# One kernel, one change: the order of the setup, rest for GpSimd, and 100 products that nobody reads

## The chip, the cores and the metric

The kernel runs on one core of a Trainium2 chip. The metric is device time in microseconds (us). The engines are TensorE (PE, its weight loads PEld), VectorE (DVE), ScalarE (ACT), GpSimd (POOL) and SyncE (SP), which issues all DMAs. TensorE's clock is granted at 1.2 or 2.4 GHz; PEclk is the share of the higher one.

## The reference, cut to what matters

Eight batches of 256 tokens of width 128 go through two residual layers. The first is attention with 16 heads of 64, one shared key and value head, and a bias that a small net computes from the distance; then a mixture of 8 experts plus a shared one. The second is another mixture of experts and a layer norm. Its attention gathers 8 // 16 = 0 tokens a head, so that nothing of it is left but the norm.

```python
xn = ln(x, g_norm)
q = l2norm((xn @ Wq) by head) * q_scale          # 16 heads
k, v = split(xn @ Wkv); k = l2norm([null_k, k]) * k_scale; v = [null_v, v]
h = silu(ln(pos @ w0 + b0, g0)); h = silu(ln(h @ w1 + b1, g1)); bias = (h @ w2 + b2)[i - j]
attn = softmax(where(causal and mask, 8 * q @ k.T + [null_bias, bias], -inf))
x = x + moe0(ln((attn @ v) @ Wout, g_out))
x = x + ln(moe1(x, cond)) * ln_g + ln_b
```

## The kernel before, in words

The program has one hand-written instruction stream for each engine; the order in each is fixed in the code, and semaphores connect them. A stream waits in order: what stands behind a waiting instruction waits too. There is a **setup** and then ten **turns**, `turn(b, has)` for b = 0 to 9, each a loop over 16 heads h. In turn b runs the attention of batch b, the preparation (tokens, queries, keys) of batch b+1, the first mixture of batch b-1 and the second of batch b-2. Turn 0 thus has attention and preparation only, turn 1 also the first mixture from head 6 on.

**TensorE.** In the setup: the transposes and products of the bias net, the transposed tokens, four query rounds `q_round` (128x512 products in three parts of high and low halves, `split3`), the key and value round, transposes of the null key, the null value and the condition, then transposed queries (`q_transposes`), transposed keys (`k_transposes`), and the scores of two pairs of heads (`scores`). In a turn at head h: on odd heads the scores of the pair three heads ahead (LEAD), the tokens' transposes at h = 1, transposed probabilities (`p_transposes`, L465 to L467), query rounds at h = 1, 2, 3 and 5, and on even heads probabilities times values (L479 to L482). In turn 1 the output projection stands at h = 3 (L496), and at h = 6 TensorE waits until all ten pieces of the expert weights have been split in two halves. The bank `bank_m` is used in a fixed order that `m_order` lists; each use has a number, by which `m_full` and `m_free` count.

**VectorE.** In the setup: the net's layer norms (`bias_layer` with work put in between by its three arguments), token statistics (`x_stats`), sums of squares of queries and keys, inverse norms, normalised keys (L1220), the null column of the bias, null key and value columns, then `first_masks(p)`, which adds the mask row of batch 0 to the bias of two heads each (L287, L288), and `score_min`, which adds bias and scores and takes the row minimum (L1126). Masks 4 to 7 are added in turn 0 at h = 0, 2, 4, 6, the statistics of batches 2 to 7 at h = 7. `split_lo` makes the low half of a weight piece (L1105); the last three pieces fall into turn 1 after h = 1, 3 and 5.

**GpSimd.** In the setup: inverse roots (L982), low halves of the first weights, squares (L1003), normalised queries in four groups (`normalise_q`, L1013). In a turn: mask and bias of the next batch (`batch_mask`), which waits for that batch's mask row and for the head's minimum, then squares, normalised queries, and the product of outputs and inverse sums (`scale_o`).

**ScalarE** copies out of the banks, computes tanh and exp, and makes the high half of each weight piece (`split_hi`). **SP** loads the inputs, stores the relative bias when it is ready, loads it back in eight parts of two heads, then loads the `down` weights and the pieces.

The change touches `m_order`, `q_transposes`, `k_transposes`, the turn and setup streams of TensorE, `copy_k`, the setups of ScalarE and GpSimd, `score_min` and the turn and setup of VectorE.

## Time and profile before

| what | us |
|---|---|
| median of three runs | 582.88 (578.31 to 585.02) |
| profiled execution, its own time | 582.63 |
| its span, first to last instruction | 580.8 |
| TensorE busy | 519.2 |
| VectorE busy | 426.6 |
| ScalarE busy | 320.5 |
| GpSimd busy | 258.0 |
| mean PEclk | 0.951 |

The time of an execution holds 1.8 us beside the span. Busy time of TensorE is modelled from pipelined products, so that a busy TensorE need not be one at its peak; the starts of following products tell the rate.

### The profile page before, as it was taken

What the parts mean: (1) busy time and instruction counts of PE and PEld (TensorE: products, weight loads), DVE (VectorE), ACT (ScalarE), POOL (GpSimd) and SP (SyncE); (2) the same over time, 40 slices, a digit from 0 to 9 for tenths busy, and PEclk for the clock granted to TensorE, in tenths of its full rate; (3) what the DMA queues carried; (4) which work ended last, traced back from release to release, by engine and by line L of the source; (5) the groups of instructions that cost most, each with busy time, mean ns of one, the idle gap of its engine ahead of it and who ended that gap; (6) DMA issues with size and microseconds to landing.
All of it is one profiled execution on the core that took longest, in us unless ns stands there. A gap on an engine that the chain in (4) does not pass through costs nothing.

```text
span 580.8 us, 12618 instructions
## 1 busy us (share of the span) xinstructions
PE 519.2 (89%) x4036; PEld 432.6 (74%) x4036; DVE 426.6 (73%) x1746; ACT 320.5 (55%) x1011; POOL 258.0 (44%) x348
## 2 busy tenths in 40 slices
PE   2479779899999999999999999999999889988876
PEld 1346556788878877888788887888788677977865
DVE  4978966497569976787679857986689656755864
ACT  2347785456666574667565756666565645531211
POOL 3619678426571827363744576274718200201000
PEclk9859988699999999999999999999999989999997
DMA  7271240010111011102110120102110211020000
GB/s 205 63 266 39 68 116 23 3 36 3 38 38 38 2 46 40 39 2 47 37 38 1 29 57 3 37 2 47 38 38 2 47 38 38 1 47 0 1 11 10
DMA packets 29921, 23.71 MB, mean 41 GB/s; under 512 B 1752, under 2 KB 27928, under 8 KB 29728
## 3 DMA queue, kind: packets, MB, share of 16 engines
q1 hardware_dynamic: 29856, 22.91, 15.5%
q8 instruction: 33, 0.54, 0.4%
q14 instruction: 32, 0.26, 0.2%
HBM read 21.65 MB, written 1.25 MB: 39 GB/s over the span
## 4 chain that ended last, share of the span: by engine, by line
PE 67%; DVE 18%; issue 8%; ACT 6%; DMA 1%; POOL 0%; DVEq 0%; SPq 0%; POOLq 0%; ACTq 0%
PE bank_d L575 10%; PE bank_s L455 8%; PE bank_m L496 5%; PE bank_g L430 5%; PE bank_pv L479 4%; PE bank_g L431 3%; PE bank_g L432 3%; PE bank_u L430 3%; PE bank_u L432 3%; PE bank_u L431 3%; PE bank_d L604 3%; PE bank_m L444 2%; PE bank_pt L465 2%; DVE prob L1126 2%; PE bank_pt L467 2%
## 5 line engine op out<-in xcount | busy, mean ns | idle before, releaser
L844 ACT ACTIVATE prob<-prob,s_min 128x129 f32<-128x129 f32 (+1 forms) x256 | 114.3, 451 | 32.7 <-DVE s_min L1126 32.5
L287 POOL TENSOR_TENSOR bias_b<-bias_all,mask_row 128x257 f32<-128x257 f32 x112 | 79.6, 711 | 22.5 <-DVE mask_row L1171 22.5
L1126 DVE CUSTOM_DVE_ANT_0 prob<-bank_s,bias_b 128x129 f32<-128x129 f32 (+1 forms) x256 | 80.7, 353 | 8.0 <-issue 6.5
L863 ACT ACTIVATE act_g<-bank_g 128x512 f32<-128x512 f32 x72 | 42.5, 590 | 66.4 <-PE bank_g L432 66.4
L575 PE MATMUL bank_d<-down,hid 128*128 128x128 f32 x576 | 77.5, 277 | 1.2 <-DVE acc L1321 1.2
L853 ACT ACTIVATE probT<-bank_pt 128x384 f32<-128x384 f32 x128 | 62.1, 485 | 29.0 <-PE bank_pt L467 28.2
L455 PE MATMUL bank_s<-kT,qT 64*128 64x129 f32 (+1 forms) x512 | 63.2, 367 | 13.1 <-DVE s_min L1126 6.8
L1020 POOL TENSOR_TENSOR oT<-oT,r_rep 128x1024 f32<-128x1024 f32 x16 | 38.1, 2382 | 78.4 <-DMA r_rep<-bias_by_distance 78.4
L575 PEld LDWEIGHTS bank_d<-down,hid 128*128 128x128 f32 x576 | 69.9, 191 | 3.0 <-DVE acc L1321 2.6
L1013 POOL TENSOR_TENSOR qn<-q_raw,rn 128x512 f32<-128x512 f32 x32 | 34.0, 1065 | 83.1 <-DVE rn L1099 83.0
L1298 DVE SCALAR_TENSOR_TENSOR hid<-act_g,bank_g 128x512 f32<-128x512 f32 x72 | 49.0, 681 | 27.9 <-ACT act_g L863 27.1
L430 PE MATMUL bank_g<-yT_hi,w_hi 128*128 128x256 f32 x184 | 61.9, 336 | 5.9 <-DVE hid L1302 3.3
L1307 DVE TENSOR_TENSOR hid<-hid,bank_u 128x512 f32<-128x512 f32 x96 | 63.8, 664 | 3.3
L455 PEld LDWEIGHTS bank_s<-kT,qT 64*128 64x128 f32 x512 | 35.8, 197 | 25.5 <-issue 15.9
L430 PE MATMUL bank_u<-yT_hi,w_hi 128*128 128x256 f32 x184 | 52.9, 288 | 0.0
L431 PE MATMUL bank_g<-yT_hi,w_lo 128*128 128x256 f32 x184 | 52.7, 286 | 0.0
L431 PE MATMUL bank_u<-yT_hi,w_lo 128*128 128x256 f32 x184 | 52.6, 286 | 0.0
L432 PE MATMUL bank_u<-yT_lo,w_hi 128*128 128x256 f32 x184 | 52.6, 286 | 0.0
L432 PE MATMUL bank_g<-yT_lo,w_hi 128*128 128x256 f32 x184 | 52.5, 286 | 0.0
L288 POOL TENSOR_TENSOR bias_b<-bias_all,mask_row 128x129 f32<-128x129 f32 x112 | 51.6, 460 | 0.0
L430 PEld LDWEIGHTS bank_g<-yT_hi,w_hi 128*128 128x128 f32 x184 | 35.8, 195 | 19.3 <-DVE hid L1298 8.4
L844 ACT ACTIVATION_READ_ACCUMULATOR prob<-prob,s_min 128x1 f32 x256 | 49.2, 192 | 0.0
(225 smaller groups left out, 1364.0 us busy)
## 6 DMA issues: line engine op xcount, KB each, us to landing
r_rep<-bias_by_distance SPq DMA_DIRECT2D x44, 256.0 KB, 4.1
hid<-in_split SPq DMA_DIRECT2D x9, 295.0 KB, 3.0
bias_all<-bias_by_distance SPq DMA_DIRECT2D x8, 256.0 KB, 5.1
down<-in_down SPq DMA_DIRECT2D x1, 1984.0 KB, 10.2
out<-norm SPq DMA_DIRECT2D x8, 128.0 KB, 3.9
x_sb<-in_x SPq DMA_DIRECT2D x1, 768.0 KB, 9.0
bias_b<-in_split SPq DMA_DIRECT2D x1, 584.0 KB, 6.0
oT<-in_rows SPq DMA_DIRECT2D x1, 384.0 KB, 6.6
```

Source lines behind the costliest of these rows:

```text
L287: engine.tensor_tensor(bias_b[:, h, SB1:SB1 + S + 1], bias_all[:, h, :], mask[:, SB1:SB1 + S + 1], ALU.add)
L288: return engine.tensor_tensor(bias_b[:, h, SB0:SB0 + P + 1], bias_all[:, h, P:S + 1], mask[:, SB0:SB0 + P + 1], ALU.add)
L430: nc.tensor.matmul(dst, a_hi, b_hi, start=True, stop=False)
L431: nc.tensor.matmul(dst, a_lo, b_hi, start=False, stop=False)
L432: return nc.tensor.matmul(dst, a_hi, b_lo, start=False, stop=True)
L455: mm = nc.tensor.matmul(bank_s[j][:, at:at + w], q[rows, t * P:(t + 1) * P], kT[rows, at:at + w], start=True, stop=True)
L575: mm = nc.tensor.matmul(bank_d[:, t * D:(t + 1) * D], hid[:, h0:h0 + P], dn("w2", e * HC + c), start=(c == 0), stop=(c == HC - 1))
L844: i = nc.scalar.activation(p[:, at:at + w], p[:, at:at + w], ACT.Exp, scale=-1.0, bias=s_min[:, n % PROBS, t:t + 1], accum_out=s_sum[:, t, ...
L853: nc.scalar.activation(probT[:, h % 4, :], bank_pt[:, 0:3 * P], ACT.Copy).then_inc(pt_copied, 1)
L1126: i = V.tensor_tensor_reduce(out=prob[:, n % PROBS, at:at + w], in0=bank_s[h % 2][:, at:at + w], in1=bias_b[:, h, at:at + w], scale=1.0, s ...
L1298: i = V.scalar_tensor_tensor(out=h, in0=act_g[:, 0:w], scalar=1.0, in1=bank_g[:, 0:w], op0=ALU.add, op1=ALU.mult)
L1307: V.tensor_tensor(h, h, bank_u[:, 0:w], ALU.mult).then_inc(u_read, 1)
```

## The change: what it does

It reorders the setup, adds four waits to GpSimd and 100 products to TensorE, and moves masks and statistics between engines and turns.

- Keys are transposed before the first queries, on `bank_pt` and not on `bank_m`; ScalarE copies them first. The key and value round stands before the second hidden transposes.
- GpSimd squares only after VectorE has scaled the second layer (TANH1_IN); it normalises the first query group after the keys are ready and the others after four heads are masked. It then masks heads 12 to 15 of batch 0 itself, when VectorE has masked the first 12.
- VectorE computes the null key after the net's scaling and not before it, the statistics of batch 1 after the relative bias, the null column before the last sum, and shift of values and tokens of batch 1 after the first four minima. Masks 4 and 5 both stand at h = 0 of turn 0. Of the statistics, batch 2's stay at h = 7 of turn 0, those of batches 3 to 7 go to turn 1 after h = 4; GpSimd's roots are split in the same way, at h = 9 of turns 0 and 1.
- ScalarE copies the third query round before the second tanh.
- `repeat_product(n, dst)` issues n equal 128x512 products of the first query weights with themselves into a bank that nobody reads then: 16 before the keys' transposes, once the relative bias is ready, 8 before the second scores, and 4 at each head of turn 0 and at heads 0 to 2 of turn 1, 24 + 64 + 12 = 100.

```diff
 GROUPS = HEADS // 4
 HALF = HEADS // 2
+LATE = HEADS - 4
 E = 8
...
 LEAD = 3
 PROBS = 6
+FILL = 4
 D_ALL = ["YT", "LOG0"] + [f"D{e}" for e in range(X0)] + ["X1T", "LOG1", "WT", "WB0", "WB1", "DOWN"]
...
 def m_order(has):
-    return [name for name, part in M_ALL if has[part]]
+    names = [name for name, part in M_ALL if has[part]]
+    if not has["att"] and has["pre"]:
+        names.remove("KT")
+        names.insert(names.index("QP0"), "KT")
+    return names
 def m_first(b):
...
 HT0, HW1, HT1, HW2 = range(1, 5)
 TANH0_IN, HS0, HT0_COPIED, TANH1_IN, HS1, HT1_COPIED = range(1, 7)
-NET0_VAR, X0_VAR, NET1_VAR, X1_VAR, X_VAR = range(1, 6)
-NET0_ROOT, X0_ROOT, NET1_ROOT, X1_ROOT, X_ROOT = range(2, 7)
+NET0_VAR, X0_VAR, NET1_VAR, X1_VAR, X2_VAR, X_VAR = range(1, 7)
+NET0_ROOT, X0_ROOT, NET1_ROOT, X1_ROOT, X2_ROOT, X_ROOT = range(2, 8)
 NK_T, NV_T, COND_T0, COND_T1, COND, NULL_OUT = range(1, 7)
-KT_ZEROED, NK_COLUMNS, NV_COPIED, LOGIT, SET = range(1, 6)
+KT_ZEROED, NULL_COLUMN, NK_COLUMNS, NV_COPIED, LOGIT, SET = range(1, 7)
 COND_COPIED0, COND_COPIED1 = range(1, 3)
-set_bank = {"Q0": bank_m, "Q1": bank_g, "Q2": bank_u, "Q3": bank_d, "KV": bank_s[0]}
+set_bank = {"Q0": bank_m, "Q1": bank_g, "Q2": bank_u, "Q3": bank_d, "KV": bank_s[0],
+            "KT": bank_pt}
 @block.sync
...
 def q_transposes(p, bq, b, has):
-    take_m(f"QP{p}", b, has)
+    if b == -1 and p == 0:
+        pe.wait_ge(m_free, m_use("KT", b, has))
+    else:
+        take_m(f"QP{p}", b, has)
     pe.wait_ge(qn_ready, bq * GROUPS + p // 2 + 1)
...
     mm.then_inc(m_full, 1)
 def k_transposes(b, has):
-    take_m("KT", b, has)
+    dst = set_bank["KT"] if b == -1 else bank_m
+    if b != -1:
+        take_m("KT", b, has)
     pe.wait_ge(kn_ready, b + 2)
     for t in range(T):
-        mm = nc.tensor.transpose(bank_m[:, t * P:(t + 1) * P], kn[:, t, :], ident)
+        mm = nc.tensor.transpose(dst[:, t * P:(t + 1) * P], kn[:, t, :], ident)
     mm.then_inc(m_full, 1)
...
 if moe and 6 < h < 6 + X0:
     gate_up(h - 6, m)
+if b == 0 or (b == 1 and h < 3):
+    if (b, h) == (0, 0):
+        pe.wait_ge(set_act, COND_COPIED1)
+    repeat_product(FILL, bank_g)
 if att and (b, h) != (0, 0):
...
             if h == 8:
                 null_output()
+def repeat_product(n, dst):
+    for _ in range(n):
+        nc.tensor.matmul(dst[:], hi("wq", 0, P), hi("wq", 0, 512), start=True, stop=True)
 def cond_logits():
...
 q_round(2, -1, first)
 q_round(3, -1, first)
+kv_round(-1, first)
 hidden_transposes(1)
-kv_round(-1, first)
 pe.wait_ge(net_dve, HT1_COPIED)
...
         mm = nc.tensor.transpose(dst[0:DH, i * P:(i + 1) * P], row("cond")[:, b0:b0 + DH], ident)
     mm.then_inc(set_pe, 1)
+pe.wait_ge(rel_ready, 1)
+repeat_product(4 * FILL, bank_pv)
+k_transposes(-1, first)
 q_transposes(0, 0, -1, first)
-k_transposes(-1, first)
 pe.wait_ge(set_dve, NK_COLUMNS)
-scores(0, 0, m_use("KT", -1, first))
+scores(0, 0, m_use("QP0", -1, first))
 q_transposes(1, 0, -1, first)
+repeat_product(2 * FILL, bank_pv)
 scores(1, 0, m_use("QP1", -1, first))
...
 wait(act, s_full, (b + 1) * HEADS)
 copy_m("KT", b, has, kT[:, SB1:SB1 + S], kscale[:, 0:1])
-nc.scalar.activation(kT[:, SB0:SB0 + P], bank_m[:, 0:P], ACT.Copy,
+from_bank = set_bank["KT"] if b == -1 else bank_m
+nc.scalar.activation(kT[:, SB0:SB0 + P], from_bank[:, 0:P], ACT.Copy,
                      scale=kscale[:, 0:1]).then_inc(m_free, 1)
...
 copy_q_round(0, -1, first)
 copy_q_round(1, -1, first)
+copy_q_round(2, -1, first)
 net_tanh(1)
-copy_q_round(2, -1, first)
 copy_q_round(3, -1, first)
...
                          src[0:DH, :].rearrange("p (b n) -> p b n", b=4), ACT.Copy).then_inc(set_act, 1)
 act.wait_ge(set_dve, KT_ZEROED)
+copy_k(-1, first)
 copy_q(0, 0, -1, first)
-copy_k(-1, first)
 copy_q(1, 0, -1, first)
...
 if has["att"] and h == 11:
     scale_o(0, b)
-if isinstance(b, int) and b == 0 and h == 9:
+if b == 0 and h == 9:
+    pool.wait_ge(set_var, X2_VAR)
+    inverse_root(x_rstd[:, 2 * T:3 * T], x_var[:, 2 * T:3 * T]).then_inc(set_root, 1)
+if b == 1 and h == 9:
     pool.wait_ge(set_var, X_VAR)
-    inverse_root(x_rstd[:, 2 * T:B * T], x_var[:, 2 * T:B * T]).then_inc(set_root, 1)
+    inverse_root(x_rstd[:, 3 * T:B * T], x_var[:, 3 * T:B * T]).then_inc(set_root, 1)
 if has["pre"]:
...
 pool.wait_ge(set_var, NET1_VAR)
 inverse_root(y_rstd[:], y_var[:]).then_inc(set_root, 1)
+pool.wait_ge(net_dve, TANH1_IN)
 for k in range(QROUNDS):
     square(k, -1, first)
-    if k == 1:
-        pool.wait_ge(set_var, X1_VAR)
-        inverse_root(x_rstd[:, T:2 * T], x_var[:, T:2 * T]).then_inc(set_root, 1)
-for g in range(GROUPS):
+pool.wait_ge(set_var, X1_VAR)
+inverse_root(x_rstd[:, T:2 * T], x_var[:, T:2 * T]).then_inc(set_root, 1)
+pool.wait_ge(kn_ready, 1)
+normalise_q(0, -1, first)
+pool.wait_ge(first_bias, 4)
+for g in range(1, GROUPS):
     normalise_q(g, -1, first)
+pool.wait_ge(first_bias, LATE)
+for h in range(LATE, HEADS):
+    if h % 2 == 0:
+        pool.wait_ge(bias_loaded[h // 2], 16)
+    mask_bias(nc.gpsimd, h, 0).then_inc(late_bias, 1)
 for b in range(B + 2):
...
 n = b * HEADS + h
 dve.wait_ge(s_full, n + 1)
-if b == 0:
+if b == 0 and h < LATE:
     dve.wait_ge(first_bias, h + 1)
+elif b == 0:
+    dve.wait_ge(late_bias, h - LATE + 1)
 else:
...
             split_lo(piece_at(b, h - 1))
         if isinstance(b, int) and b == 0:
-            if h in (0, 2, 4, 6):
-                first_masks(HALF // 2 + h // 2)
+            if h == 0:
+                first_masks(4)
+                first_masks(5)
             if h == 7:
-                x_stats(2 * T, B * T)
+                dve.wait_ge(ld_x, 16)
+                x_stats(2 * T, 3 * T)
             if h == 10:
-                dve.wait_ge(set_root, X_ROOT)
+                dve.wait_ge(set_root, X2_ROOT)
                 dve.wait_ge(set_pe, COND)
                 dve.wait_ge(set_pe, NULL_OUT)
                 V.tensor_copy(null_out[:], bank_u[:, 0:D]).then_inc(set_dve, 1)
+        if b == 1 and h == 4:
+            x_stats(3 * T, B * T)
+        if b == 1 and h == HEADS - 1:
+            dve.wait_ge(set_root, X_ROOT)
 def bias_layer(layer, after_var, after_gain, after_hidden):
...
     V.tensor_scalar(kscale[:], kscale[:], -SCALE_QK, None, ALU.mult)
     chain.link(V.tensor_reduce(ss[:, NSUM - 1:NSUM], nk_sq[:, 0:DH], AX, ALU.add))
-def mask_and_key():
-    null_key()
+def null_column():
+    dve.wait_ge(ld_krows, 16)
+    null = krow("null_bias")
+    V.scalar_tensor_tensor(out=bias_all[:, :, S], in0=null, scalar=-2.0, in1=null, op0=ALU.mult,
+                           op1=ALU.add).then_inc(set_dve, 1)
+def mask_of_first():
     dve.wait_ge(ld_mask, 16)
...
 bias_layer(0, first_stats, first_tokens, lambda: None)
 x_low(-1)
-bias_layer(1, mask_and_key, second_stats, lambda: sum_squares(0, -1))
+bias_layer(1, mask_of_first, null_key, lambda: sum_squares(0, -1))
 sum_squares(1, -1)
-sum_squares(2, -1)
 dve.wait_ge(net_pe, HW2)
 V.tensor_scalar(rel[:, 0:S], bank_pv[0:HEADS, 0:S], col("b2", HEADS), -1.0, ALU.add,
                 ALU.mult).then_inc(rel_ready, 1)
+second_stats()
+sum_squares(2, -1)
 sum_squares(3, -1)
+null_column()
 sum_squares(4, -1)
 inverse_norms_end()
 normalise_k()
-dve.wait_ge(ld_krows, 16)
-null = krow("null_bias")
-V.scalar_tensor_tensor(out=bias_all[:, :, S], in0=null, scalar=-2.0, in1=null, op0=ALU.mult, op1=ALU.add)
 chain.link(V.tensor_tensor(nk_scale, kscale[:], rn[:, NSUM - 1:NSUM], ALU.mult))
     i = V.tensor_scalar(kT[:, at:at + 1], bank_s[1][:, 0:1], nk_scale, None, ALU.mult)
 i.then_inc(set_dve, 1)
-dve.wait_ge(ld_krows, 16)
-shift_values(0)
 dve.wait_ge(set_pe, NV_T)
 V.tensor_copy(nv_rep, bank_d[:, 0:P]).then_inc(set_dve, 1)
-dve.wait_ge(set_root, X1_ROOT)
-normalise_x(0)
 dve.wait_ge(head_lo, 2)
+dve.wait_ge(mask_ready, 1)
 first_masks(0)
...
 score_min(2, 0)
 score_min(3, 0)
+shift_values(0)
+dve.wait_ge(set_root, X1_ROOT)
+normalise_x(0)
 first_masks(3)
-dve.wait_ge(ld_x, 16)
 for b in range(B + 2):
```

## Rows read from the trace of the kernel before

**Rows 1.** The page's first part: busy us, share of the span, instructions.
```profile
PE 519.2 (89%) x4036; PEld 432.6 (74%) x4036; DVE 426.6 (73%) x1746; ACT 320.5 (55%) x1011; POOL 258.0 (44%) x348
```

**Rows 2.** Table by stretch: us, busy of PE, PEld, DVE, ACT, POOL, PEclk, DMA, GB/s.
```profile
41.69:86.78 45.09, 36.81 (x249) 25.07 (x249) 36.74 (x151) 34.51 (x115) 34.16 (x44) 0.87 0.28 72
86.78:92.15 5.37, 5.26 (x26) 3.11 (x26) 4.15 (x12) 3.41 (x12) 4.74 (x5) 0.68 0.06 10
104.42:114.30 9.88, 9.88 (x47) 7.99 (x47) 3.19 (x17) 3.74 (x13) 4.36 (x8) 0.50 0.01 2
114.30:580.80 466.50, 438.80 (x3570) 376.86 (x3568) 344.59 (x1416) 257.36 (x815) 189.44 (x258) 0.98 0.11 27
29.67:41.69 12.02, 8.74 (x39) 5.27 (x39) 8.85 (x45) 6.01 (x22) 0.16 (x1) 0.50 0.81 311
25.50:26.00 0.50, 0.00 (x0) 0.00 (x0) 0.47 (x2) 0.00 (x0) 0.42 (x1) 0.69 0.94 190
```

**Rows 3.** Timeline of PE: start us, us, line, operation, tiles, [idle before, releaser].
```profile
15.65 0.40 PE L430 MATMUL bank_u<-w_hi,xnT_hi 128*128 128x512 f32 x1
...
16.82 0.40 PE L432 MATMUL bank_d<-w_lo,xnT_hi 128*128 128x512 f32 x1
...
41.69 0.80 PE L430 MATMUL bank_m<-w_hi,xnT_hi 128*128 128x512 f32 x1 [0.44 <-DVE xnT_lo L1191]
...
86.78 0.52 PE L430 MATMUL bank_m<-w_hi,xnT_hi 128*128 128x512 f32 x1 [1.69 <-DVE xnT_lo L1191]
...
104.42 0.48 PE L465 MATMUL bank_pt<-mats,prob 128*128 128x128 f32 x1 [1.25 <-DVE w_lo L1105]
```

**Rows 4.** Waits of PE from 41.6 to 86.9 us: total, times, longest.
```profile
PE bank_m L430 <- DVE xnT_lo L1191: 2.1, 2, 1.7
PE bank_s L455 <- DVE s_min L1126: 1.9, 1, 1.9
PE bank_pt L465 <- ACT probT L853: 1.9, 3, 0.9
PE bank_pv L479 <- ACT oT L806: 1.0, 1, 1.0
PE bank_m L430 <- ACT qT L791: 0.6, 1, 0.6
PE bank_m L531 <- ACT qT L791: 0.5, 1, 0.5
PE bank_m L430 <- ACT q_raw L791: 0.4, 1, 0.4
```

**Rows 5.** Timeline of DVE, setup, turn 0 and turn 1.
```profile
14.62 0.15 DVE L1525 TENSOR_TENSOR kscale<-cols 128x1 f32<-128x1 f32 x1
...
15.33 1.47 DVE L1171 SCALAR_TENSOR_TENSOR mask_row<-mask_u,big 128x256 f32<-128x256 uint8 x2
...
18.48 0.48 DVE L1503 BATCH_NORM_STATS2 x_stat<-x_sb 128x6 f32<-128x128 f32 x2
...
22.19 0.46 DVE L1551 TENSOR_SCALAR prob<-bank_pv,cols 16x256 f32<-16x256 f32 x1
...
25.53 1.34 DVE L1220 TENSOR_TENSOR kn<-kv_raw,rn 128x128 f32<-128x128 f32 x2
...
30.16 0.41 DVE L287 TENSOR_TENSOR bias_b<-bias_all,mask_row 128x257 f32<-128x257 f32 x1
...
32.33 0.28 DVE L1126 CUSTOM_DVE_ANT_0 prob<-bank_s,bias_b 128x129 f32<-128x129 f32 x1
...
42.12 0.62 DVE L1171 SCALAR_TENSOR_TENSOR mask_row<-mask_u,big 128x256 f32<-128x256 uint8 x2
...
61.40 2.41 DVE L1503 BATCH_NORM_STATS2 x_stat<-x_sb 128x6 f32<-128x128 f32 x12
63.84 0.91 DVE L1506 BATCH_NORM_AGGREGATE x_mv<-x_stat 128x2 f32<-128x6 f32 x12
...
100.79 0.26 DVE L1134 RECIPROCAL r_sum<-s_sum 128x16 f32<-128x16 f32 x1 [0.42 <-ACT prob L844]
```

More of the change, by code:

```diff
@@ L316, in build @@
         kn_ready, val_ready = sem("kn_ready"), sem("val_ready")
-        batch_bias, mask_ready, first_bias = sem("batch_bias"), sem("mask_ready"), sem("first_bias")
+        batch_bias, mask_ready = sem("batch_bias"), sem("mask_ready")
+        first_bias, late_bias = sem("first_bias"), sem("late_bias")
         s_full, s_read, p_ready = sem("s_full"), sem("s_read"), sem("p_ready")
```

## The prediction

> **What bounds the kernel now.** I read the page first: TensorE shows busy for 519.2 of 580.8 us, the other engines far less [rows 1]. Then the table by stretch [rows 2], cut where the change ends: from 114.30 us on TensorE is busy for 438.8 of 466.5 us at a clock of 0.98. Nothing there is edited, so what the front gains or loses is handed on to the end. The question is when TensorE gets through head 6 of turn 1, where it now resumes at 104.42 us [rows 3].
>
> The front has four stretches. In the setup TensorE waits for others, and VectorE is the busy one: the first query rounds run from before 15.65 to 17 us, but the first real round of turn 0 starts at 41.69 [rows 3]. Turn 0 (41.69 to 86.78) takes 45.1 us, with TensorE busy for 36.8 at a mean clock of 0.87 [rows 2] and waits that add up to 8.4 us [rows 4]. Turn 1 up to the output projection (86.78 to 92.15) runs at 0.68, and the 9.88 us from head 6 on at 0.50, which is 1.2 GHz, though TensorE is busy for all of it [rows 2]. The granted clock falls where the engine had stood still: in the half microsecond from 25.50 on, with no product in it, it comes to 0.69, and from 29.67 to 41.69 it is 0.50 [rows 2]; the rounds at 86.78 and the transposes at 104.42 follow waits of 1.69 and 1.25 us [rows 3].
>
> **Setup, on VectorE.** The two mask rows take 1.47 us at 15.33, beside GpSimd's squares, but 0.62 at 42.12, where GpSimd does nothing [rows 5]. GpSimd now squares only after VectorE's net scaling, so they save 0.85 us; the scaling right behind them is of the same kind, and I take 0.75 for it (0 to 0.85). The null key (14.62 to 15.33) leaves the path to the relative bias, 0.7 us, and so do the statistics of batch 1, which begin at 18.48: 0.9 us, for their 0.48 and two short steps [rows 5]. Against these 3.2 us the squares start later, their first two sums are awaited, and the second layer's gating product may be the slow one instead: 0.6 to 1.2. So the relative bias is ready 2.0 to 2.6 us before the present 22.65 us (22.19 plus 0.46 [rows 5]). Its store and the eight bias loads leave SP in the same order and as much earlier; the first mask add, at 30.16, comes so late after VectorE's other work that I count them as hidden. If that cover were gone, the loads would still be 2 us earlier than now.
>
> The inverse norms have the same sums and the statistics in front of them, so they start only 0 to 0.8 us earlier. Normalising the keys takes 1.34 us at 25.53, beside GpSimd's first query group [rows 5]; GpSimd now waits for it, which leaves about 0.55: keys 0.8 to 1.6 us earlier. The price of that wait is queued behind it on GpSimd: the first query group starts between 0.3 earlier and 0.5 us later than now, groups 1 to 3 wait for four masked heads, then four late masked heads come. GpSimd is busy for 0.16 us between 29.67 and 41.69 [rows 2], so all this has room; were it late, heads 12 to 15 would wait for it, ten heads on. The shift of the values and the normalising of batch 1 move behind the first scores, and with the null column done earlier the first mask add moves from 30.16 to between 26.1 and 26.9. At 1.08 us a pair of heads (two pairs from 30.16 to 32.33 [rows 5]) the first score minimum moves from 32.33 to between 28.3 and 29.1. The keys' own bank lets their copy run before the queries are there; the first scores then start near 28 and end with the masks. The key use comes before the first query use in the bank's count on both sides, so no wait is added by it.
>
> **Setup, the products.** Products of 128x512 follow each other every 0.234 us at 2.4 GHz: five steps from 15.65 to 16.82 [rows 3]. The first 16 take 3.8 us from about 21 us on and end before the keys: hidden. At half the clock they would take 7.5 and cost 2 to 3. The 8 in front of the second scores take 1.9 us and start at 28.6 to 29.4, while the minima whose wait they cover end at 29.5 to 30.2: the second scores are about 1.1 us late, 2.5 if the clock falls in the thin 3 us around the first scores.
>
> With two scores of 0.9 us the third minimum starts at 32.2. Then VectorE has that pair (1.1), the shift and batch 1 (0.9, uncontended), three mask pairs where it had two (3.3), and the low half of the tokens (about 0.5): the first round of turn 0 at 38.0; at the good ends 37.2, with the clock down 39.3. I take 38.4, a little for the clock, that is **-3.3 us** (ends -4.5 and -2.4).
>
> **Turn 0.** Each head gets 4 products, and 64 stand between the first rounds of turns 0 and 1: 64 x 0.234 = 15.0 us. What they may replace is 45.1 x (1 - 0.87) = 5.9 us of low clock [rows 2] and waits [rows 4]. The products stand right in the waits for probability copies (1.9), for the output copy (1.0), for the raw queries (0.4) and in 0.9 of the 1.69 before 86.78; the wait for the minima (1.9) goes anyway, since ten of twelve statistics tiles leave turn 0, which have 3.3 us there [rows 5]. The waits for query copies (0.6, 0.5) have no product between their ends and stay. So 6.1 + 5.9 = 12.0 us go and 15.0 come: **+3.0 us**. Bounds: 36.8 us busy, less 5.9, plus 15.0 is 45.9 us of TensorE work, +0.8 with no wait left; with no cover but the clock it is +9.1. ScalarE (34.5) and GpSimd (34.2) are busy for less than that, and VectorE (36.7) loses masks and statistics [rows 2], so the lighter VectorE buys nothing more: the products make TensorE the bound of turn 0. That is the choice on which the forecast hangs.
>
> On that price the Trainium skill can be read otherwise. In "TensorE: Matmul & The Clock Gate", section "Back-to-back issue gap", it says that in a real stream of weight loads and matmuls one with 512 columns costs about 131 ns, and about 216 in isolation. By the first, 64 of them would be an estimated 8.4 us and the forecast 6.6 us lower; this trace's five steps speak for the second.
>
> **Turn 1 to the output projection.** 5.37 x (1 - 0.68) = 1.7 us of low clock go [rows 2], the 4 products of head 2 come (0.9): **-0.8 us** (ends -1.7 and +0.9). The scaled outputs that the projection reads hang on a chain that begins with a transpose at the end of turn 0 and moves along with it.
>
> **Turn 1, heads 3 to 6.** Once the projection is read VectorE works almost without a gap up to the last weight piece (its idle spell before 100.79 is 0.42 us [rows 5]), and TensorE waits 1.25 us for that piece [rows 3]. Into VectorE's queue, after head 4, go ten statistics tiles: twelve take 2.41 and 0.91 us [rows 5], ten 2.8, and 0.1 for the last step: 2.9 us, less the idle 0.42: **+2.5 us** (ends 0, if more of that time proves idle, and +3.3). Behind it in the queue are minima 8 and 9, the output scaling, and the last piece, for which TensorE waits. GpSimd's ten roots at head 9 come while it waits for the norms, and their reader is a turn later. TensorE stands still longer than before, so I leave the 9.88 us at 0.50 as they are.
>
> **Sum.** -3.3 + 3.0 - 0.8 + 2.5 = +1.4 us, on the profiled execution's 582.63 us: **584.0 us**. That execution is 0.25 us under the median of three (582.88). A change under 1%, 5.8 us, cannot be told here from none; the three runs span 6.7 us.
>
> **Rivals.**
> A, slower: the clock falls around the first scores and stays down. For: it was at 0.50 from 29.67 to 41.69, and after head 6 a fully busy TensorE stayed there for 9.9 us [rows 2]. Against: 8 wide products follow at once. TensorE is the bound from 38 us on, so each us at half clock then costs 0.5. A fall near 29 that lasts to 45 costs 0.9 more in the setup and 3.5 in turn 0, a second such fall there 3.5: 584.0 + 8 = 592. It decides from about 10 us of half clock within turn 0. Chance 0.13.
> B: the products keep the clock up beyond head 6, 9.88 x 0.50 = 4.9 us: 579.1. Against: they stop at head 2, and the wait grows. Chance 0.10.
> C: the products overlap and cost less than their step. At 0.131 us it is 6.6 less: 577.4. For: they repeat one weight and one operand, which no row shows; against: the 0.234. Chance 0.06.
> D: the statistics find cover and the setup reaches its good end, -2.5 - 1.2: 580.3. Chance 0.09.
> That the products do not hold the clock at all, so that the change fails at what it says, is A's far end.
>
> **Numbers.** The forecast has 0.62 and its own range 580 to 588 (setup -1.2 to +0.9, turn 0 -2.2 to +3, statistics -2.5 to +0.8, not all at once). The range for 8 in 10 reaches into B, C, D and A: 577 to 589. Faster than 576.8: C 0.04, B 0.03, D 0.03, the forecast 0.02, together 0.12. Slower than 588.7: A 0.10 and the forecast 0.02, 0.12. Within 1%: 0.76.
>
> **What would show it.** First score minimum at 28.3 to 29.1; first round of turn 0 at 38.4; clock 1.00 from there to about 100 us; turn 0 48 us long, with about 2 us of TensorE's waits left; a wait of 3.5 us or so for the last weight piece, head 6 of turn 1 at 105.8; 0.50 for some 10 us after it. Wrong would be a turn 0 of 45 us or less (more idle time than I count), head 6 before 102, a clock of 0.50 inside turn 0, or products closer than 0.234 us.

## The result, and the profile after

The changed kernel takes 584.72 us (median of 20 runs, 580.49 to 589.69), the kernel before 581.84 (20 runs, 575.42 to 585.02). The ratio is 1.0077, with a 95% interval of 1.0049 to 1.0104: slower by 0.8%. Each ratio sets the undisturbed runs of a kernel against those that the kernel before had beside it, so that it need not equal the quotient of two medians in this text.

The profiled execution spans 586.9 us, 6.1 more than that of before, but its time of 588.73 is the second longest of its 20. What it has lost at head 6 of turn 1 is 3.4 us, which lies near the 2.9 between the medians. The first part of its page, to be held against [rows 1]:

```profile
PE 535.5 (91%) x4136; PEld 449.0 (76%) x4136; DVE 425.2 (72%) x1739; ACT 320.3 (55%) x1011; POOL 260.6 (44%) x357
```

TensorE has 100 instructions and 16.3 us more, VectorE a little less work. The table by stretch (columns as in [rows 2]): turn 0, turn 1 to the output projection, heads 3 to 6, the time behind head 6, and the rest.

```profile
38.87:87.88 49.01, 46.11 (x312) 33.82 (x312) 32.18 (x119) 34.65 (x115) 35.27 (x52) 1.00 0.26 66
87.88:92.36 4.48, 4.48 (x29) 3.09 (x29) 3.54 (x12) 3.39 (x12) 3.85 (x5) 1.00 0.02 5
92.36:107.84 15.48, 9.31 (x70) 7.04 (x68) 11.39 (x56) 6.46 (x19) 11.98 (x19) 0.97 0.08 20
107.84:117.50 9.66, 9.66 (x46) 7.96 (x46) 3.01 (x16) 3.74 (x13) 4.45 (x6) 0.51 0.01 3
117.50:586.90 469.40, 442.50 (x3570) 380.23 (x3568) 345.69 (x1417) 257.39 (x815) 189.42 (x258) 0.97 0.11 26
```

Against [rows 2] and [rows 3]: the first query round of turn 0 comes at 38.87 and not at 41.69 (-2.8 us). Turn 0 takes 49.0 us and not 45.1 (+3.9), at a clock of 1.00 and not 0.87, with 9.3 us more busy time. The stretch to the projection is 0.9 shorter, heads 3 to 6 (12.27 us before, from 92.15 to 104.42) 3.2 longer. Head 6 starts 3.4 us late, and behind it TensorE still runs at half clock for most of 9.7 us.

What TensorE still waits for in turn 0 (line of the waits: total, times, longest; before, [rows 4], it was 8.4 us in all):

```profile
PE bank_m L438 <- DVE xnT_lo L1232: 1.1, 2, 0.8
PE bank_pv L490 <- ACT oT L831: 0.7, 1, 0.7
PE bank_m L438 <- ACT qT L816: 0.6, 1, 0.6
PE bank_m L544 <- ACT qT L816: 0.6, 1, 0.6
```

TensorE around the first two pairs of scores and at head 6 (timeline, columns as in [rows 3]):

```profile
21.00 3.90 PE L724 MATMUL bank_pv<-w_hi 128*128 128x512 f32 x16
...
27.66 0.93 PE L466 MATMUL bank_s<-kT,qT 64*128 64x129 f32 x8 [0.56 <-ACT qT L816]
...
28.85 3.51 PE L724 MATMUL bank_pv<-w_hi 128*128 128x512 f32 x8
32.29 0.93 PE L466 MATMUL bank_s<-kT,qT 64*128 64x129 f32 x8
...
107.84 0.48 PE L476 MATMUL bank_pt<-mats,prob 128*128 128x128 f32 x1 [4.43 <-DVE w_lo L1144]
```

Sixteen products take 3.90 us, a step of 0.234 to 0.244. The eight before the second scores take 3.51 us, nearly the 3.9 that sixteen took: there the clock had fallen after the first scores (0.52 from 30 to 32 us).

VectorE in the setup and in turn 1:

```profile
14.85 0.63 DVE L1212 SCALAR_TENSOR_TENSOR mask_row<-mask_u,big 128x256 f32<-128x256 uint8 x2
15.86 0.61 DVE L1532 SCALAR_TENSOR_TENSOR act_g<-act_g,y_mv,y_rstd 128x128 f32<-128x128 f32 x2 [0.39 <-POOL y_rstd L1008]
...
20.04 0.47 DVE L1602 TENSOR_SCALAR prob<-bank_pv,cols 16x256 f32<-16x256 f32 x1
...
24.92 0.49 DVE L1261 TENSOR_TENSOR kn<-kv_raw,rn 128x128 f32<-128x128 f32 x2
...
28.59 0.29 DVE L1167 CUSTOM_DVE_ANT_0 prob<-bank_s,bias_b 128x129 f32<-128x129 f32 x1
...
30.05 1.13 DVE L294 TENSOR_TENSOR bias_b<-bias_all,mask_row 128x129 f32<-128x129 f32 x1
31.11 1.26 DVE L293 TENSOR_TENSOR bias_b<-bias_all,mask_row 128x257 f32<-128x257 f32 x1
...
33.25 0.29 DVE L1167 CUSTOM_DVE_ANT_0 prob<-bank_s,bias_b 128x129 f32<-128x129 f32 x1 [0.68 <-issue]
...
100.51 2.02 DVE L1550 BATCH_NORM_STATS2 x_stat<-x_sb 128x6 f32<-128x128 f32 x10
102.56 0.77 DVE L1553 BATCH_NORM_AGGREGATE x_mv<-x_stat 128x2 f32<-128x6 f32 x10
...
104.18 1.76 DVE L1201 SCALAR_TENSOR_TENSOR yn<-yn,y_mv,y_rstd 128x128 f32<-128x128 f32 x2
...
107.03 0.75 DVE L1144 TENSOR_TENSOR w_lo<-hid,w_hi 128x578 fp32r<-128x578 f32 x1
```

The output scaling and the last weight piece of turn 1 were, in the kernel before:

```profile
101.53 0.99 DVE L1160 SCALAR_TENSOR_TENSOR yn<-yn,y_mv,y_rstd 128x128 f32<-128x128 f32 x2
...
103.61 0.75 DVE L1105 TENSOR_TENSOR w_lo<-hid,w_hi 128x578 fp32r<-128x578 f32 x1
```

The mask rows take 0.63 and not 1.47 us, the keys 0.49 and not 1.34 [rows 5]; `no_rest`, below, tells how much of this is GpSimd's rest. The relative bias ends at 20.51 (22.65 before), the first minimum starts at 28.59 (32.33). In turn 1 the ten statistics tiles fill VectorE from 100.51 to 103.45, and the output scaling behind them takes 1.76 us where it took 0.99; the last piece is split 3.4 us later than before.

### The profile page after: what moved, and what is told of

It is laid out like the page before. It is cut to its first block, busy times and chain, and to the rows that moved or that the text cites. A ratio compares the mean times of both kernels' runs of the same rounds, so it can differ in the third digit from the quotient of the medians.

```text
span 586.9 us, 12822 instructions
## 1 busy us (share of the span) xinstructions
PE 535.5 (91%) x4136; PEld 449.0 (76%) x4136; DVE 425.2 (72%) x1739; ACT 320.3 (55%) x1011; POOL 260.6 (44%) x357
## 3 DMA queue, kind: packets, MB, share of 16 engines
HBM read 21.65 MB, written 1.25 MB: 39 GB/s over the span
## 4 chain that ended last, share of the span: by engine, by line
PE 69%; DVE 16%; issue 7%; ACT 4%; POOL 2%; DMA 1%; DVEq 0%; SPq 0%; POOLq 0%; ACTq 0%
PE bank_d L588 10%; PE bank_s L466 8%; PE bank_g L438 5%; PE bank_m L507 5%; PE bank_pv L490 4%; PE bank_g L439 3%; PE bank_g L440 3%; PE bank_u L438 3%; PE bank_u L440 3%; PE bank_u L439 3%; PE bank_d L617 3%; PE bank_m L455 2%; PE bank_pt L476 2%; PE bank_g L724 2%; PE bank_pt L478 2%
## 5 line engine op out<-in xcount | busy, mean ns | idle before, releaser
L870 ACT ACTIVATE prob<-prob,s_min 128x129 f32<-128x129 f32 (+1 forms) x256 | 114.4, 451 | 32.2 <-DVE s_min L1167 31.9
L293 POOL TENSOR_TENSOR bias_b<-bias_all,mask_row 128x257 f32<-128x257 f32 x116 | 81.6, 704 | 14.9 <-DVE mask_row L1212 8.5
L466 PE MATMUL bank_s<-kT,qT 64*128 64x129 f32 (+1 forms) x512 | 60.7, 356 | 9.7 <-ACT qT L816 5.7
L466 PEld LDWEIGHTS bank_s<-kT,qT 64*128 64x128 f32 x512 | 34.5, 190 | 21.6 <-issue 13.2
## 6 DMA issues: line engine op xcount, KB each, us to landing
bias_b<-in_split SPq DMA_DIRECT2D x1, 584.0 KB, 6.1
```

Of the source, the lines that this page charges most:

```text
L293: engine.tensor_tensor(bias_b[:, h, SB1:SB1 + S + 1], bias_all[:, h, :], mask[:, SB1:SB1 + S + 1], ALU.add)
L466: mm = nc.tensor.matmul(bank_s[j][:, at:at + w], q[rows, t * P:(t + 1) * P], kT[rows, at:at + w], start=True, stop=True)
L870: i = nc.scalar.activation(p[:, at:at + w], p[:, at:at + w], ACT.Exp, scale=-1.0, bias=s_min[:, n % PROBS, t:t + 1], accum_out=s_sum[:, t, ...
```

## The experiments

All kernels but those said to start from the kernel before are edits of the changed kernel. In the tables "first round" is the start of the first query round of turn 0.

### Taking the two large terms away, one at a time and together

`no_turn_products`, without the 76 products of turns 0 and 1:

```diff
-                    if b == 0 or (b == 1 and h < 3):
-                        if (b, h) == (0, 0):
-                            pe.wait_ge(set_act, COND_COPIED1)
-                        repeat_product(FILL, bank_g)
```

> The changed kernel without its 76 products in turns 0 and 1; the 24 of the setup stay. Theory 1 (the products are the work that bounds turn 0): turn 0 shrinks from 49.0 us to 41 to 43 although the clock falls again somewhere in it, head 6 of turn 1 starts 5 to 8 us earlier than the changed kernel's 107.84, and the whole is 5 to 8 us faster than the changed kernel, about 1 to 3 us faster than the kernel before. Theory 2 (the products pay for themselves in the clock): turn 0 takes 47 us or more with a clock near 0.87, and the whole is as slow as the changed kernel or slower.

`stats_turn0`, with the statistics of batches 3 to 7 back at h = 7 of turn 0:

```diff
                             x_stats(2 * T, 3 * T)
+                            x_stats(3 * T, B * T)
...
-                    if b == 1 and h == 4:
-                        x_stats(3 * T, B * T)
```

> The changed kernel with all token statistics back in turn 0, head 7. Theory 1: TensorE is the bound of turn 0, so twelve tiles of statistics there cost it nothing (turn 0 stays within 0.5 us of 49.0), while the wait before head 6 of turn 1 shrinks from 4.43 to about 1.3 us; 3.2 us faster than the changed kernel, still 1 to 2 us slower than before. Theory 2 (VectorE still paces turn 0): turn 0 grows by 2 us or more, and the gain is under 1.5 us.

`both_undone`, both edits:

> The changed kernel without the 76 products of the turns and with all token statistics back in turn 0, so that the new setup order and the lighter masks remain. Theory 1: turn 0 takes 42 to 45 us, as the minima wait for the statistics again, head 6 starts at about 98 to 101, and the whole is 8 us faster than the changed kernel and 3 to 4 us faster than before: the setup's gain alone. Theory 2: no faster than the kernel before, as the setup's gain is eaten by a lower clock.

| kernel | first round | turn 0, clock | head 6 at (wait) | median us (runs) | ratio to before |
|---|---|---|---|---|---|
| before | 41.69 | 45.09, 0.87 | 104.42 (1.25) | 581.84 (20) | 1 |
| changed | 38.87 | 49.01, 1.00 | 107.84 (4.43) | 584.72 (20) | 1.0077 (1.0049 to 1.0104) |
| no_turn_products | 37.85 | 43.26, 0.94 | 101.85 (5.06) | 581.92 (12) | 0.9987 (0.9948 to 1.0026) |
| stats_turn0 | 38.69 | 48.94, 1.00 | 105.59 (2.42) | 582.85 (12) | 1.0027 (0.9988 to 1.0065) |
| both_undone | 37.77 | 43.18, 0.95 | 97.56 (1.31) | 578.34 (6) | 0.9855 (0.9792 to 0.9919) |

Without the products turn 0 is 5.8 us shorter, although its clock is lower. The whole gained less than the 5 to 8 us that were expected against the changed kernel: 2.8 us by the medians in the table, some 5 us by the ratios. With both undone the rest of the change is faster than the kernel before (by how much, see `both_undone_again`; 0.9855 rests on few runs).

With the statistics back, turn 0 is no longer than in the changed kernel (48.94 to 49.01 us): with the products in it TensorE sets the pace there, and VectorE's 2.8 us of statistics are covered. Head 6 starts 2.2 us earlier, but the wait before it is 2.42 us and not the expected 1.3. Heads 3 to 6 take 13.45 us, 2.0 less than in the changed kernel and still 1.2 more than in the kernel before. The statistics thus account for 2.0 of the 3.2 us. What remains is seen in VectorE's timeline of `stats_turn0`:

```profile
101.53 1.31 DVE L1201 SCALAR_TENSOR_TENSOR yn<-yn,y_mv,y_rstd 128x128 f32<-128x128 f32 x2
...
103.93 1.60 DVE L1144 TENSOR_TENSOR w_lo<-hid,w_hi 128x578 fp32r<-128x578 f32 x1
```

Beside GpSimd's squares and masks the two operations take 1.2 us more than the 0.99 and 0.75 of the kernel before. `before_turn_products`, below, has the same two durations and 13.46 us for this stretch; without products in the turns the stretch takes 12.3 and 12.4 us in the two traces of `both_undone`, and 13.4 in `setup_16` and `order_only`. It depends on where GpSimd stands when VectorE comes to these operations.

### The turn products on the kernel before, and twice as many

`before_turn_products` is the kernel before with nothing but the 76 products (the block above put in at the same place):

> The kernel before with nothing but the 76 products of turns 0 and 1 added. Theory 1 (TensorE bound in turn 0): turn 0 grows from 45.1 to 48 to 50 us although its clock rises from 0.87 to near 1; head 6 starts at 107 to 109 instead of 104.42; 2.5 to 5 us slower than before. Theory 2: same or faster than before, since the 5.9 us of low clock and the waits are worth as much as the products.

It takes 587.6 us (4 runs), ratio 1.0104 (1.005 to 1.0158). Its turn 0, by the table by stretch:

```profile
40.97:89.80 48.83, 46.04 (x314) 33.84 (x312) 36.07 (x151) 34.87 (x115) 34.44 (x44) 1.00 0.26 67
```

That is 3.7 us more than the 45.09 of [rows 2]. The products alone make the kernel slower by 1.0%, or 6 us, where 2.5 to 5 were expected. The trace shows 3.7 of them in turn 0 and 1.2 in heads 3 to 6; 0.9 come back before the projection. Its statistics are all in turn 0, and yet the wait for the minima [rows 4] is gone from it.

`products_doubled`:

```diff
-                        repeat_product(FILL, bank_g)
+                        repeat_product(2 * FILL, bank_g)
```

> The changed kernel with 8 instead of 4 unread products per head in turn 0 and the first three heads of turn 1 (152 instead of 76). Theory 1 (TensorE bounds turn 0 and a product is worth its 0.234 us step there, the clock being at 1.00 already): the 64 further products of turn 0 add 15.0 us, less at most 1 us of the 2.9 us that TensorE still stands there, so turn 0 takes 63 to 64 us instead of 49.0; the 12 of turn 1 add 2.8 us. The median comes to 601 to 603 us, 1.032 to 1.036 of the kernel before. Theory 2 (a chained product costs half of that, and the rest of the 3.9 us that the products added to turn 0 was lost at hand-overs): turn 0 takes 56 to 58 us and the median is 592 to 594. Theory 3 (the products keep the clock up beyond head 6 of turn 1 if there are enough of them): the stretch of low clock behind head 6 goes, which gives back about 4 us of either.

It takes 599.73 us (4 runs), ratio 1.0319 (1.024 to 1.0397). Its turn 0:

```profile
39.53:103.58 64.05, 62.05 (x379) 46.88 (x377) 29.86 (x117) 35.25 (x114) 33.94 (x52) 0.97 0.20 51
```

64 more products lengthen turn 0 by 15.04 us, 0.235 each. This is a net figure: TensorE stands still for 0.9 us less than in the changed kernel, and in the five microseconds from 50 us on its clock is 0.66, which costs an estimated 1.7 us; without both a product comes to 0.22. The turn's length is what the first theory expected (the whole is 1 to 3 us faster than its 601 to 603), and the lower price that rival C rested on does not hold here. That the clock would be at 1.00 throughout does not hold either: it fell to 0.50 in the midst of a TensorE that was busy for all of these five microseconds, behind 1.95 us of sixteen 64x8 products. By the 131 ns that the Trainium skill, "TensorE: Matmul & The Clock Gate", section "Back-to-back issue gap", states for a stream, it would have been an estimated 8.4 us; the trace disagrees. The third theory falls as well: head 6 has the same wait of 4.43 us, and the 12 us behind it have a mean clock of 0.66 (0.61 in the changed kernel).

### What the products replace: the clock of turn 0

`no_products`, without any of the 100 (the statistics still in turn 1):

```diff
-            repeat_product(4 * FILL, bank_pv)
...
-            repeat_product(2 * FILL, bank_pv)
```

> The changed kernel without any of the 100 products. Theory 1: the 16 in front of the keys are hidden and the 8 in front of the second scores cost up to 2.5 us, so without them the first round of turn 0 starts 0 to 2 us earlier than 38.87 if the clock is not decisive; the whole within 2 us of the kernel that drops only the turn products. Theory 2 (the setup products hold the clock for the first scores): scores at half clock from 27 us on, first round of turn 0 at 39.5 or later, and the whole 1 to 3 us slower than with the 24.

`order_only`, as `no_products` with the statistics back in turn 0; of the change only the order, the resting GpSimd and the moved masks stay:

> As both_undone, but also without the 24 products of the setup: of the change only the order, GpSimd's waits, the keys' bank and the moved masks are left. Theory 1: the setup products are worth little; first round of turn 0 between 38 and 40, head 6 at about 98 to 100, whole 3 to 5 us faster than the kernel before, within 2 us of both_undone. Theory 2 (they hold the clock for the start): 2 to 4 us slower than both_undone.

They take 578.88 us (12 runs), ratio 0.9948 (0.9917 to 0.9979), and 577.23 (12 runs), ratio 0.992 (0.988 to 0.9961). Turn 0 of `no_products` in the table by stretch:

```profile
39.66:80.81 41.15, 33.75 (x249) 23.16 (x249) 28.90 (x119) 33.96 (x115) 34.80 (x50) 0.95 0.31 74
```

The same of `order_only`:

```profile
38.63:85.02 46.39, 36.24 (x249) 25.16 (x249) 35.05 (x140) 34.32 (x115) 34.07 (x50) 0.89 0.27 67
```

The first round of `no_products` came at 39.66, as its second theory had it, and its clock was at 0.50 from 38 to 42 us; but the whole was no slower than with the 24 products.

The 5.2 us between the two turns are not the statistics: `stats_in_gap`, below, has the same turn 0 as `no_products` instruction by instruction and took 46.41. The difference sits at one place. In `order_only` TensorE's timeline has

```profile
55.95 0.38 PE L499 MATMUL bank_m<-mats,r_sum 128*16 128x128 f32 x1 [2.80 <-ACT kv_raw L810]
```

and from there to 64 us the clock is 0.50; in `no_products` this wait is not there and the clock stays at 1.00 from 44 us on. Why ScalarE is late in the one the other engines' timelines of `order_only` tell:

```profile
47.33 5.58 DVE L1138 TENSOR_TENSOR w_lo<-hid,w_hi 128x590 fp32r<-128x590 f32 x1
...
54.26 0.40 ACT L864 ACTIVATE prob<-prob,s_min 128x129 f32<-128x129 f32 x1 [2.58 <-DVE s_min L1161]
...
55.53 0.37 ACT L810 ACTIVATE kv_raw<-bank_m 128x256 f32<-128x256 f32 x1
```

The low half of a weight piece holds VectorE for 5.58 us, beside a GpSimd that is busy without a gap up to 52.27. The next minimum waits behind it in VectorE's queue, ScalarE's exp waits for that minimum, the copy `kv_raw` stands behind the exp, and TensorE waits for the copy. In `no_products` the same split is short:

```profile
48.33 1.44 DVE L1138 TENSOR_TENSOR w_lo<-hid,w_hi 128x590 fp32r<-128x590 f32 x1
```

Of the eight traces with the new order and no product in turn 0 six have this stall (a first split of 5.55 to 5.58 us), and in five of them TensorE then waits 1.5 to 2.8 us for `kv_raw`. The two without it have the shortest turns 0, 41.15 and 43.18 us. It is not the whole of the scatter: `no_turn_products` has the stall and takes 43.26. The kernel before has not got it (0.79 us).

These eight traces show turn 0 between 41.2 and 47.8 us long, 44.9 on average, at clocks from 0.82 to 0.95. The four with four products a head show 48.8 to 49.0, at 1.00. Three of these four have the stall of 5.6 us as well, and it costs them nothing. So with four products a head turn 0 holds its clock and loses its scatter, but at the price of its worst case and more: against the average, 15.0 us of products give back 11.

### Products only where TensorE waits

`waits_filled`: `both_undone` with 16 products in turn 1, where its trace has TensorE waiting:

```diff
+                    if b == 1 and h in (1, 5):
+                        repeat_product(6 if h == 1 else 3, bank_g)
                     if pre and h in Q_AT:
...
+                    if b == 1 and h == 5:
+                        repeat_product(2, bank_g)
...
+                        repeat_product(5, bank_g)
                         pe.wait_ge(lo_split, PIECES)
```

> As both_undone (no products in turn 0, statistics back in turn 0), with 16 products put where TensorE stands still in turn 1: 6 before its first query round, 2 before the scores of head 5, 3 before its last round, 5 before the wait for the last weight piece. Theory 1 (a product costs its 0.234 us only where TensorE has work waiting): head 6 starts within 0.6 us of both_undone's 97.56, and where the clock then stays at 1.00 through head 6, as it did in both_undone's profile but not in most of its runs, the median of the runs comes down from 578 to about 574. Theory 2 (products there do not change the clock): median as both_undone, 0.50 after head 6 in most runs.

It takes 578.49 us (12 runs), ratio 0.9938 (0.9906 to 0.997), no better than `both_undone` and far from the expected 574. The wait before head 6 went from 1.31 to 0.22 us and the clock behind it stayed at 1.00, but it did so in the profiled execution of `both_undone` too, behind the 1.31; the kernel before fell to 0.50 behind 1.25 [rows 2, 3]. `both_undone_again` was made for this:

> The kernel of both_undone once more (no products in the turns, the statistics of batches 3 to 7 back in turn 0; the new setup order, the resting GpSimd and the 24 setup products stay). Theory 1 (its gain is the setup's 3 to 4 us at the first query round, and what it showed above that was the chance of few runs and of one profiled execution at a full clock behind head 6): ratio 0.990 to 0.995, like the kernel without any product (0.992). Theory 2 (the 24 setup products give something of their own): ratio 0.983 to 0.989 again, and the clock behind head 6 of turn 1 at 1.00 in the profiled execution.

It takes 580.12 us (12 runs), ratio 0.994 (0.9889 to 0.9991). This time, behind 1.33 us of wait at the same place, the clock was 0.50 for nearly 10 us (0.58 over the 12 us behind it). The 0.9855 of the first six runs was not reached again, and a wait of about 1.3 us may or may not cost the clock here; what decides it the traces do not show.

### The setup: GpSimd's rest, and its 24 products

`no_rest`, without the three waits that make GpSimd rest:

```diff
-            pool.wait_ge(net_dve, TANH1_IN)
...
-            pool.wait_ge(kn_ready, 1)
...
-            pool.wait_ge(first_bias, 4)
```

> The changed kernel without GpSimd's three waits (for the net's scaling, the keys, and the first four masked heads). If resting is what shortened VectorE's setup, the mask rows, the scaling, the gating and the keys are slow again (1.2 to 1.5 us instead of 0.5 to 0.6 each where they meet GpSimd), the first score minimum starts 1.5 to 3 us later than 28.59, and the first round of turn 0 1 to 3 us later than 38.87. If the new order alone did it, both stay within 0.5 us.

One run, 585.61 us, for the trace only; what the rest is worth in the whole it does not tell. VectorE's timeline:

```profile
14.57 0.63 DVE L1209 SCALAR_TENSOR_TENSOR mask_row<-mask_u,big 128x256 f32<-128x256 uint8 x2
15.59 2.25 DVE L1529 SCALAR_TENSOR_TENSOR act_g<-act_g,y_mv,y_rstd 128x128 f32<-128x128 f32 x2 [0.39 <-POOL y_rstd L1008]
...
25.88 1.34 DVE L1258 TENSOR_TENSOR kn<-kv_raw,rn 128x128 f32<-128x128 f32 x2
...
29.32 1.13 DVE L294 TENSOR_TENSOR bias_b<-bias_all,mask_row 128x129 f32<-128x129 f32 x1
...
32.00 0.28 DVE L1164 CUSTOM_DVE_ANT_0 prob<-bank_s,bias_b 128x129 f32<-128x129 f32 x1
```

The mask rows stay at 0.63 us, against the expectation: since the null key no longer stands in front of them they are done before GpSimd's squares begin, and the new order alone made them fast. The net's scaling is what meets the squares now, 2.25 us and not 0.61. The keys take 1.34 us again (0.49 with the rest) and the first minimum starts 3.4 us later than in the changed kernel. Yet the second scores start only 1.1 us later (33.35) and the first query round 1.0 us (39.91): in the changed kernel the 8 products at half clock hold the second scores up, in `no_rest` they ran at full clock (2.10 us). So of the rest's 3.4 us the changed kernel has 1.0 at the first round.

`setup_16`, `both_undone` without the 8 products before the second scores:

```diff
-            repeat_product(2 * FILL, bank_pv)
```

> As both_undone, but of the 24 setup products only the 16 ahead of the key transposes stay; the 8 before the second pair of scores go. Theory 1 (the 8 stand on TensorE's path between the first scores and the first query round, and the 16 hold the clock up for the transposes): the first query round starts 0.3 to 1 us earlier than the 37.8 us of both_undone, ratio 0.985 to 0.99. Theory 2 (VectorE's minima and masks set the first query round, and TensorE would only wait instead): first query round at 37.7 to 38.6 us, ratio as that of both_undone within the measurement.

It takes 578.5 us (12 runs), ratio 0.9983 (0.9943 to 1.0024), first round at 39.56. The second scores follow the first by 2.29 us there and by 4.63 in the changed kernel, so the 8 products do hold them up by 2.3 us. But taking them out brings nothing at the first round: from the first scores to the first query round it is 11.2 us here and in the changed kernel (10.5 and 11.2 in the two traces of `both_undone`), since VectorE is at its masks meanwhile. That its first scores start 1.1 us later than those of `both_undone` comes from ahead of the edit; in the eleven traces with this setup order and GpSimd's rest they started between 27.2 and 28.7 us. Whether the 24 setup products give anything the runs do not settle: with them 0.9855 and 0.994, with 16 of them 0.9983, with none 0.992, and the intervals overlap except the first with the third. The 0.9983 looks worse than it is: the medians of all runs of that time, 578.5 and 582.69, give 0.993.

### Statistics where VectorE has nothing to do

`stats_in_gap`, `no_products` with the ten tiles two heads earlier:

```diff
-                    if b == 1 and h == 4:
+                    if b == 1 and h == 2:
                         x_stats(3 * T, B * T)
```

> The changed kernel without any of the 100 products (as no_products) and with the ten statistics tiles of turn 1 two heads earlier, behind VectorE's work of head 2, where VectorE in no_products stands still for 5.4 us until the output projection is there. Theory 1 (the statistics cost TensorE time only because they stand in VectorE's queue between the projection and the last weight piece): turn 0 stays at 41 to 42 us, projection to head 6 takes 12.3 to 13.5 us instead of 15.5, head 6 of turn 1 comes at 98 to 100 us instead of 101.7, the ratio to the kernel before falls from 0.995 to 0.989 to 0.992. Theory 2 (what is saved before head 6 is given back behind it, in the clock or in later waits, since the kernel with the statistics in turn 0 came to no clearly better time than this one): head 6 as early, but the ratio stays at 0.993 to 0.997.

It takes 576.02 us (12 runs), ratio 0.9925 (0.9893 to 0.9958). VectorE's timeline:

```profile
87.95 2.03 DVE L1544 BATCH_NORM_STATS2 x_stat<-x_sb 128x6 f32<-128x128 f32 x10
90.01 0.77 DVE L1547 BATCH_NORM_AGGREGATE x_mv<-x_stat 128x2 f32<-128x6 f32 x10
...
94.26 0.42 DVE L1176 TENSOR_TENSOR yn<-bank_m,null_out 128x256 f32<-128x256 f32 x1 [3.27 <-PE bank_m L507]
...
100.25 0.82 DVE L1195 SCALAR_TENSOR_TENSOR yn<-yn,y_mv,y_rstd 128x128 f32<-128x128 f32 x2
```

The same work now lies in the spell before the output projection is read, of which 3.27 us are left, and the output scaling takes 0.82 us. From projection to head 6 it is 13.4 us and not 15.5, the wait before head 6 is 2.42 us and not 4.43. Head 6 itself comes at 103.8 and not at the expected 98 to 100, as turn 0 had its dip and its stall in this execution. The ratio lies between the two theories (0.989 to 0.992 and 0.993 to 0.997), and its interval overlaps that of `no_products`: the 2.1 us are shown for the stretch, not for the whole. This kernel and `order_only` beat both the kernel before (by under 1%) and the changed one.

## Why the prediction was right, and where its steps missed

I forecast 584.0 us and "within 1%" as the likeliest case; measured are 584.72 and a ratio of 1.0077. That the times agree to 0.7 us is in part luck: the 582.63 that I started from lies 0.8 us above the median of the kernel before, and the change forecast was +1.4 us where the medians differ by 2.9. The argument, that the setup's gain is spent on products in turn 0 and on statistics before head 6, held. Its terms did not all:

| step | forecast | trace |
|---|---|---|
| setup, to the first round of turn 0 | -3.3 | -2.8 |
| turn 0 | +3.0 | +3.9 |
| turn 1 to the output projection | -0.8 | -0.9 |
| heads 3 to 6 | +2.5 | +3.2 |
| at head 6 | +1.4 | +3.4 |

- **Setup.** The start was as forecast: relative bias 2.1 us earlier (2.0 to 2.6), first minimum at 28.59 (28.3 to 29.1). One reason was wrong: the mask rows are fast because they now end before the squares begin, not because GpSimd rests (`no_rest`). The miss is in the products before the second scores. I took 1.9 us for them and named half clock as the bad end; it came, 3.51 us in this execution (2.10 and 2.09 in `waits_filled` and `products_doubled`, with the same setup). The second scores started at 32.29 and VectorE reached the third minimum at 33.25, not 32.2, having stood still for only 0.68 us; the rest is two mask operations of 1.13 and 1.26 us beside GpSimd's query groups, which I had priced as if GpSimd rested. Part of it came back later: at the first round 0.5 us are missing. That is less than one trace can tell: with this very setup the first round starts between 37.77 and 38.87 in six traces (and at 39.53 with the products doubled).
- **Turn 0.** The price of a product was about right: 0.234 forecast, 0.22 to 0.235 when doubled. The busy time was right too (45.9 forecast, 46.11). What failed is a part of "the products stand right in the waits": that for the output copy stayed at 0.7 of 1.0 us, which I had counted as gone, and TensorE's waits came to 3.0 us and not 2.3. The wait for the minima went as forecast but not for the reason given, the statistics that leave turn 0: `before_turn_products` keeps them there and is rid of it too. That the lighter VectorE buys nothing more was right (`stats_turn0`: 48.94). That the 5.9 us of low clock, read from one trace, are a fixed sum was taken for granted. The kernel before has no second trace, but in the eight without products in turn 0 the same working gives 2 to 9 us.
- **Projection.** As forecast.
- **Statistics.** 2.9 us less the idle 0.42 is what VectorE's queue shows (2.4 us up to the reciprocal `r_sum`). The term missed the output scaling right behind, 1.76 and not 0.99 us, which fell beside GpSimd's squares and masks once it was shifted. The wait before head 6 was 4.43 us, forecast 3.5. But not all of it is the statistics' doing: without them (`stats_turn0`) the stretch is still 1.2 us longer than before, as the products have shifted VectorE against GpSimd. A term for that meeting is missing in the sum.
- **Behind head 6.** As forecast, 0.51 for 9.66 us (0.50 for 9.88 before). Rival B is out for this execution; in `no_rest`, with the same products and the same wait of 4.43 us, the 12 us behind head 6 had a clock of 0.84.
- **Rivals A, C and D.** A: the clock did fall at the first scores, but was back at 1.00 from 32 us on and never fell in turn 0. C is out by the doubling. D: the statistics found no cover behind head 4; two heads earlier they do, in the trace.

The forecast's +1.4 us lies under the interval of the ratio (+2.9 to +6.1 us): three terms missed, all to the same side. What the one profiled execution lost against [rows 2] behind head 6, another 2.7 us, cannot be put down to the change. From head 6 to the end the fourteen traces take between 469.5 and 479.8 us, and the change leaves TensorE's work there as it was. In that of the changed kernel 1.6 us can be seen in turn 2, where a tiny VectorE operation stands still and TensorE then waits 1.6 us for the minimum behind it (0.2 in the kernel before). VectorE's timeline:

```profile
218.69 1.61 DVE L1313 TENSOR_TENSOR chosen<-cand_left,cand 128x16 f32<-128x16 f32 x1
```

GpSimd's, which scales outputs at that time:

```profile
217.88 2.38 POOL L1046 TENSOR_TENSOR oT<-oT,r_rep 128x1024 f32<-128x1024 f32 x1 [11.11 <-DMA r_rep<-bias_by_distance]
```

## What to carry to other kernels

Work that nobody reads, put in to keep TensorE's clock up, can pay only inside waits, and even there it brought nothing measurable here (`waits_filled`). Where TensorE is already busy most of the time, count each product at its full step against the low clock that the stretch has on average. Before moving work to another turn, look in that engine's queue for the spell in which it waits for something far off; two heads' difference took 2.1 us out of the stretch. When a change shifts VectorE against GpSimd, look for two-input operations that now run beside GpSimd's: they were the term missing from this sum. And take a stretch's clock from several executions before you promise to win it back.

## What the runs showed of the hardware

- A VectorE operation with two inputs in SBUF can stand still beside GpSimd for much longer than it takes itself. In turn 0 of the changed kernel one weight piece took seven times its 0.79 us of the kernel before. VectorE's timelines, of the kernel before and of the changed one:

```profile
49.38 0.79 DVE L1105 TENSOR_TENSOR w_lo<-hid,w_hi 128x590 fp32r<-128x590 f32 x1
...
48.29 5.58 DVE L1144 TENSOR_TENSOR w_lo<-hid,w_hi 128x590 fp32r<-128x590 f32 x1
```

GpSimd's over the same time:

```profile
48.06 1.05 POOL L1029 TENSOR_TENSOR sq<-q_raw 128x512 f32<-128x512 f32 x1
49.05 0.74 POOL L293 TENSOR_TENSOR bias_b<-bias_all,mask_row 128x257 f32<-128x257 f32 x1
...
52.77 0.47 POOL L294 TENSOR_TENSOR bias_b<-bias_all,mask_row 128x129 f32<-128x129 f32 x1
54.82 1.04 POOL L1029 TENSOR_TENSOR sq<-q_raw 128x512 f32<-128x512 f32 x1 [1.58 <-ACT q_raw L816]
```

  GpSimd runs without a gap from before 48.29 to 53.24, and the split ends 0.63 us after that, at 53.87: it had let a whole chain of GpSimd's instructions go first, and ran in their first gap. The 1.61 us of `chosen` end at 220.30, GpSimd's scaling at 220.26. The Trainium skill, "SBUF — State Buffer", section "SBUF: two separate sides", says that VectorE and GpSimd share a pair of ports as an exclusive lock: whoever starts first has it for its whole instruction, and the other blocks. The traces agree, and add that the one that is blocked can lose several rounds in a row. It cost nothing in turn 0 of the changed kernel, where TensorE was the bound; in `order_only` it made TensorE wait 2.80 us.
- The same program, in different executions, has its clock at 1.00 or at 0.50 behind the same wait: 1.00 behind 1.31 us, and 0.50 for nearly 10 us behind 1.33, in two traces of one kernel. Its length varies too: behind a wait of 4.43 us it was at 0.50 for some 9 us in the changed kernel and for some 4 in `no_rest`.
- At half clock eight products take 3.51 us, at full clock sixteen take 3.90. A filler put in to keep the clock up costs nearly double when it comes too late.
